# Expert routing with a fixed region of the row buffer for each expert, filled chunk by chunk

### What does this kernel compute?

```python
# layer 0, xn = layernorm(x): one expert of 8 for each token
top1 = argmax(xn @ gate_w.T + gate_b)
ffn0[token] = relu(xn @ w1[e].T + b1[e]) @ w2[e].T + b2[e]      # e = top1[token]
s = scan(h = h @ A + uB_t) @ C.T + D                            # the branch beside it
# layer 1, x1 = x + layernorm(attention(x)): two experts of 8 for each token
probs = softmax(x1 @ gate_w + gate_b); top_v, top_i = top_k(probs, 2)
ffn1[token] = sum over both of top_v * (gelu(x1 @ W1[e] + b1[e]) @ W2[e] + b2[e])
```

### Which lines change?

Each expert gets a region of 8192 + 256 rows of the buffer, so that a row's slot no longer depends on the counts of the experts ahead of it. Choice, counts, rank and scatter go by chunk in layer 0. The pad rows are written once, to a spare area behind the regions and to a buffer of pads; when all counts are known, SyncE copies 256 pads behind the last row of each region, at an address that it loads from a table. A second table has the first row of every tile, and the expert stage loads this into a register ahead of each row load. Layer 1 uses the same functions with all tiles in one chunk.

```diff
+REGION = TOKENS + SLOTS
+SPARE = EXPERTS * SLOTS
+ROWS = EXPERTS * REGION + SPARE
...
+def route(nc, link, t, r, c, n, counted, ready):
+
+    link.eng.wait_ge(counted, c + 1)
+    width = n * EXPERTS
+    by_tile = lambda x: x[:].rearrange("p b n -> p (b n)")[:, 0:width].rearrange("p (t e) -> p t e", e=EXPERTS)
+    by_expert = lambda x: x[:].rearrange("p b n -> p (b n)")[:, 0:width].rearrange("p (t e) -> p e t", e=EXPERTS)
+    total, upto, work = r["total"], r["upto"], r["work"]
+    tiles = slice(c * n, (c + 1) * n)
+    start = r["region"][:] if c == 0 else r["filled"][:]
+    link(nc.vector.tensor_copy(total[:], by_expert(r["ps_total"])))
+    link(nc.vector.tensor_tensor(total[:, :, 0], total[:, :, 0], start, ALU.add))
+    link(nc.vector.tensor_tensor_scan(upto[:].rearrange("p e t -> p (e t)"), r["restart"][:].rearrange("p e t -> p (e t)"),
+                                      total[:].rearrange("p e t -> p (e t)"), 0.0, ALU.mult, ALU.add))
+    link(nc.vector.tensor_copy(r["filled"][:], upto[:, :, n - 1]))
+    link(nc.vector.tensor_tensor(work[:], upto[:].rearrange("p e t -> p t e"), by_tile(r["ps_total"]), ALU.subtract))
+    link(nc.vector.tensor_tensor(work[:], work[:], by_tile(r["ps_rank"]), ALU.add))
+    link(nc.vector.tensor_tensor(work[:], work[:], r["chosen"][:, tiles, :], ALU.mult))
+    link(nc.vector.tensor_reduce(r["slot_f"][:], work[:], AX_X, ALU.add))
+    nc.vector.tensor_copy(r["slot"][:, tiles], r["slot_f"][:]).then_inc(ready, 1)
+    link.eng.wait_ge(ready, c + 1)
...
+def tile_table(nc, link, t, r, n_tiles, ready):
+
+    link(nc.vector.tensor_copy(r["ends"][:], r["filled"][0:1, :]))
+    link(nc.vector.tensor_tensor(r["count"][:], r["filled"][0:1, :], r["region"][0:1, :], ALU.subtract))
     link(nc.vector.tensor_scalar(r["count_i"][:], r["count"][:], float(SLOTS - 1), None, ALU.add))
     link(nc.vector.tensor_single_scalar(r["count_i"][:], r["count_i"][:], SLOTS.bit_length() - 1,
                                         ALU.arith_shift_right))
     link(nc.vector.tensor_copy(r["count"][:], r["count_i"][:]))
-    link(nc.vector.tensor_tensor_scan(r["last"][:], t["ones"][:, 0:EXPERTS], r["count"][:], 0.0,
+    link(nc.vector.tensor_tensor_scan(r["last"][:], t["ones"][0:1, 0:EXPERTS], r["count"][:], 0.0,
                                       ALU.mult, ALU.add))
-    link(nc.vector.tensor_tensor(r["base"][:], r["last"][:], r["count"][:], ALU.subtract))
-    link(nc.vector.tensor_scalar(r["base"][:], r["base"][:], float(SLOTS), None, ALU.mult))
-    link(nc.vector.tensor_tensor(r["upto"][:], r["upto"][:], over(r["base"][:], n, 1), ALU.add))
-    link(nc.vector.tensor_tensor(flat(r["upto"]), flat(r["upto"]), flat(r["chosen"]), ALU.mult))
-    link(nc.vector.tensor_reduce(r["slot_f"][:], r["upto"][:], AX_X, ALU.add))
-    link(nc.vector.tensor_copy(r["slot"][:], r["slot_f"][:]))
-
     link(nc.vector.tensor_tensor(r["ended"][:], over(t["tile_no"][0:1, 0:n_tiles], EXPERTS, 2),
-                                 over(r["last"][0:1, :], n_tiles, 1), ALU.is_ge))
+                                 over(r["last"][:], n_tiles, 1), ALU.is_ge))
     link(nc.vector.tensor_reduce(r["expert_f"][:], r["ended"][:], AX_X, ALU.add))
-    nc.vector.tensor_scalar(r["expert"][:], r["expert_f"][:], float(EXPERTS - 1), None,
-                            ALU.min).then_inc(ready, 1)
-
-
-def route_counts(nc, pe, t, r, n_assign, counted):
-
-    flat = r["chosen"][:].rearrange("p t e -> p (t e)")
-    for a in range(n_assign):
-        part = flat[:, a * 512:(a + 1) * 512]
-        nc.tensor.matmul(r["ps_rank"][:, a, :], t["before"][:], part, start=True, stop=True)
-        last = nc.tensor.matmul(r["ps_total"][:, a, :], t["ones"][:], part, start=True, stop=True)
+    link(nc.vector.tensor_tensor(r["ended"][:], r["ended"][:], over(r["count"][:], n_tiles, 1), ALU.mult))
+    link(nc.vector.tensor_reduce(r["within"][:], r["ended"][:], AX_X, ALU.add))
+    link(nc.vector.tensor_tensor(r["within"][:], t["tile_no"][0:1, 0:n_tiles], r["within"][:], ALU.subtract))
+    link(nc.vector.tensor_scalar(r["within"][:], r["within"][:], float(SLOTS), None, ALU.mult))
+    link(nc.vector.scalar_tensor_tensor(r["first"][:], r["expert_f"][:], float(REGION), r["within"][:], ALU.mult, ALU.add))
+    nc.vector.tensor_scalar(r["expert"][:], r["expert_f"][:], float(EXPERTS - 1), None, ALU.min).then_inc(ready, 1)
...
+def close_regions(sp, rows, pads, ends, closed):
+
+    for e in range(EXPERTS):
+        end = sp.value_load(ends[0:1, e:e + 1], min_val=0, max_val=EXPERTS * REGION - SLOTS)
+        sp.dma_start(rows[bass.ds(end, SLOTS), :], pads[e * SLOTS:(e + 1) * SLOTS, :]).then_inc(closed, 16)
...
-                for n, (name, q, place) in enumerate(pads):
-                    sp.wait_ge(pad_made, n + 1)
-                    sp.dma_start(d[name].rearrange("(q p) d -> p q d", p=P)[:, q:q + PAD, :], pad[n % 2][:])\
-                      .then_inc(padded[n % 2], 16)
+                sp.wait_ge(pad_made, 2)
+                for b in range(2):
+                    sp.dma_start(d[f"rows{b}"][EXPERTS * REGION:ROWS, :].rearrange("(q p) d -> p q d", p=P), pad[b][:])\
+                      .then_inc(padded, 16)
+                    sp.dma_start(d[f"pads{b}"].rearrange("(q p) d -> p q d", p=P), pad[b][:]).then_inc(padded, 16)
+                sp.wait_ge(padded, 16 * 4)
+                sp.wait_ge(listed, 1)
+                close_regions(sp, d["rows0"], d["pads0"], t["ends0"], closed)
+                sp.wait_ge(closed, 16 * EXPERTS)
...
-                pool.wait_ge(routed, 1)
-                for b in range(2):
-                    pool.wait_ge(padded[b], 16 * (len(pads) // 2))
-                for i in range(TILES):
-                    pool.indirect_dma_start(d["rows0"], bass.IndirectOffsetOnAxis(t["slot0"][:, i:i + 1], 0),
-                                            t["row"][:, i, :], None).then_inc(scattered, 16)
+                for c in range(CHUNKS):
+                    pool.wait_ge(routed, c + 1)
+                    for i in range(c * CT, (c + 1) * CT):
+                        pool.indirect_dma_start(d["rows0"], bass.IndirectOffsetOnAxis(t["slot0"][:, i:i + 1], 0),
+                                                t["row"][:, i, :], None).then_inc(scattered, 16)
...
+                def counts(c):
+                    pe.wait_ge(chosen_ready, c + 1)
+                    if c:
+                        pe.wait_ge(routed, c)
+                    route_counts(nc, pe, r, c, CT, counted)
...
+                    if g >= 4 and g % 4 == 1:
+                        counts(g // 4 - 1)
...
+                def choose(c):
+                    for q in range(4 * c, 4 * c + 4):
+                        logit(q)
+                    dve.wait_ge(g_ready, 4 * c + 4)
+                    q = slice(c * CT, (c + 1) * CT)
+                    first_of(nc, link, r["chosen"][:, q, :], logits[:, q, :], best[:, q], r["work"][:], t["rank8"][:], CT,
+                             chosen_ready, c + 1)
...
-                        for q in range(4 * c - 4, 4 * c):
-                            logit(q)
-                for q in range(GROUPS - 4, GROUPS):
-                    logit(q)
-                dve.wait_ge(g_ready, GROUPS)
-                first_of(nc, link, r["chosen"][:], logits[:], best[:], r["total"][:], t["rank8"][:], TILES,
-                         chosen_ready)
-
-                route(nc, dve, link, t, r, 1, n_tiles, counted, routed)
+                        choose(c - 1)
+                    if c > 1:
+                        route(nc, link, t, r, c - 2, CT, counted, routed)
+                choose(CHUNKS - 1)
+                for c in (CHUNKS - 2, CHUNKS - 1):
+                    route(nc, link, t, r, c, CT, counted, routed)
+                tile_table(nc, link, t, r, n_tiles, listed)
...
-                    sp.dma_start(xr[j][:], rows.rearrange("(n r p) d -> n p r d", p=P, r=2)[bass.ds(n, 1)]
-                                 .rearrange("o p r d -> p (o r) d")).then_inc(x_in[j], 16)
+                    start = sp.value_load(first[0:1, bass.ds(n, 1)], min_val=0, max_val=ROWS - SLOTS)
+                    sp.dma_start(xr[j][:], rows[bass.ds(start, SLOTS), :].rearrange("(r p) d -> p r d", p=P))\
+                      .then_inc(x_in[j], 16)
                     e = sp.value_load(expert[0:1, bass.ds(n, 1)], min_val=0, max_val=EXPERTS - 1)
...
+                close_regions(sp, d["rows1"], d["pads1"], t["ends1"], closed)
...
-        slots = expert_tiles(rows) * SLOTS
-        dram("rows" + tag, slots, ROW)
-        dram("outs" + tag, rows + slots, D)
+        dram("rows" + tag, ROWS, ROW)
+        dram("outs" + tag, rows + SPARE, D)
+        dram("pads" + tag, SPARE, ROW)
```

More of the change, by code:

```diff
@@ L165, in finish, with first_of @@
         last.then_inc(sem, 1)
-def first_of(nc, link, out, values, best, work, rank8, tiles, ready=None):
+def first_of(nc, link, out, values, best, work, rank8, tiles, ready=None, count=1):
```

(77 more changed lines are left out.)

### Where does the old version spend its time?

One profiled execution on the slowest core, in us unless ns is written; L12 is line 12 of the kernel. 1 busy time (PEld: TensorE's weight loads), 2 busy tenths in 40 slices (PEclk: granted clock), 3 DMA queues, 4 the chain that ended last, 5 costly groups with the idle time before them and its releaser, 6 DMA issues. The chain is left out here.

```text
span 2719.1 us, 60157 instructions
## 1 busy us (share of the span) xinstructions
PE 2191.0 (81%) x19568; PEld 1687.8 (62%) x19568; DVE 1790.6 (66%) x4466; ACT 1242.1 (46%) x3751; POOL 1098.0 (40%) x1326
## 2 busy tenths in 40 slices
PE   4908922499999999239999999999999998899910
PEld 4407922155555554137888888888888887898910
DVE  5605756377767775767777777777777775565658
ACT  1103322066656666115555555555555554555510
POOL 1174651122212220215666666533333333455534
PEclk9958965599979999669999999999999999999965
DMA  7616834545535551210000000000000000677774
GB/s 159 137 52 207 244 116 137 49 51 57 56 42 55 56 56 19 73 38 20 21 20 20 21 20 20 19 4 4 4 4 4 4 3 12 210 224 219 226 215 114
DMA packets 196485, 204.54 MB, mean 75 GB/s; under 512 B 18224, under 2 KB 160688, under 8 KB 196272
## 3 DMA queue, kind: packets, MB, share of 16 engines
q1 hardware_dynamic: 183088, 176.00, 29.7%
q0 software_dynamic: 13312, 27.49, 2.9%
HBM read 118.33 MB, written 59.15 MB: 65 GB/s over the span
## 5 line engine op out<-in xcount | busy, mean ns | idle before, releaser
L1629 POOL TENSOR_TENSOR a_prob<-a_prob,a_rec 128x256 f32<-128x256 f32 (+1 forms) x512 | 411.2, 821 | 515.6 <-DVE a_rec L1737 515.6
L1664 ACT ACTIVATE a_prob<-a_ps_s,a_nmax 128x128 f32<-128x128 f32 (+1 forms) x1024 | 415.7, 422 | 231.5 <-DVE a_nmax L1725 231.5
L1140 DVE TENSOR_REDUCE f_nmax<-f_ps_s 128x2 f32<-128x512 f32 x512 | 338.9, 689 | 138.8 <-PE f_ps_s L1214 135.0
L1066 ACT ACTIVATE f_prob<-f_ps_t 128x512 f32<-128x512 f32 x512 | 299.6, 602 | 212.7 <-PE f_ps_t L1223 209.3
L1804 PE MATMUL a_ps_s<-a_kT,a_qT 64*128 64x128 f32 (+1 forms) x2048 | 280.7, 372 | 0.0
L606 POOL DMA_INDIRECT scratch_outs<-y,places x224 | 231.1, 1032 | 86.6 <-issue 83.5
L1725 DVE TENSOR_REDUCE a_nmax<-a_ps_s 128x2 f32<-128x256 f32 (+1 forms) x512 | 260.1, 550 | 3.5 <-PE a_ps_s L1810 2.8
L1214 PE MATMUL f_ps_s<-f_ks,f_qs 65*128 65x256 bf16 x1024 | 209.8, 289 | 29.2 <-DVE f_nmax L1140 17.6
L635 ACT ACTIVATE w_hi<-w 128x512 fp32r<-128x512 f32 x112 | 70.7, 631 | 345.9 <-DMA w<-in_w 345.3
L1223 PE MATMUL f_ps_t<-f_qs,f_ks 68*128 68x256 bf16 x1024 | 204.0, 282 | 25.0 <-DMA f_qs<-f_mT 20.2
L1821 PE MATMUL a_ps_t<-ident,a_prob 128*128 128x128 f32 x1536 | 220.7, 280 | 3.3 <-ACT a_probT L1673 2.0
(11 more groups left out here) (231 smaller groups left out, 4826.7 us busy)
## 6 DMA issues: line engine op xcount, KB each, us to landing
w<-in_w SPq DMA_DIRECT2D x112, 578.0 KB, 4.2
scratch_rows<-pad SPq DMA_DIRECT2D x28, 520.0 KB
xr<-scratch_rows SPq DMA_DIRECT2D x112, 130.0 KB, 2.3
f_qs<-f_parts SPq DMA_DIRECT2D x192, 64.0 KB
f_ks<-f_parts SPq DMA_DIRECT2D x192, 64.0 KB
scratch_xnT<-xnT_b SPq DMA_DIRECT2D x16, 256.0 KB, 2.1
scratch_x_rows<-x SPq DMA_DIRECT2D x4, 1024.0 KB, 5.6
f_slab<-scratch_xnT SPq DMA_DIRECT2D x32, 128.0 KB, 2.1
```

Source lines behind the costliest of these rows:

```text
L1066: nc.scalar.activation(prob[g % 2][:, k, :], ps_t[h % 2][:], ACT.Exp).then_inc(exp_done, 1)
L1140: nc.vector.tensor_reduce(nmax[j % 2][:, :, h], ps_s[h % 2][:].rearrange("p (r k) -> p r k", r=2), AX_X, ALU.max, negate=True).then_inc(ma ...
L1629: last = nc.gpsimd.tensor_tensor(cols, cols, over(rec[p % 2][:, q, :], (q + 1) * P, 2), ALU.mult)
L1664: last = nc.scalar.activation(prob[p % 4][:, h, cols], ps_s[p % 2][:, h, cols], ACT.Exp, bias=nmax[p % 2][:, q, h:h + 1], accum_out=sums[p ...
```

### How fast was the old version?

| | us |
|---|---|
| median of 3 runs | 2699.77 (2688.14 to 2700.98) |
| profiled execution, its own time | 2720.85 |
| span of its profile | 2719.1 |
| first of 64 row scatters of layer 0 | 121.20 |
| first row load of the first expert stage | 209.10 |
| PE busy | 2191.0 (81%) |
| DVE busy | 1790.6 (66%) |
| ACT busy | 1242.1 (46%) |
| POOL busy | 1098.0 (40%) |

### What happened to the run time?

Change in run time: -1.4%.

| | before | changed |
|---|---|---|
| median of 4 runs, us | 2700.38 (2688.14 to 2718.37) | 2669.47 (2661.02 to 2674.15) |
| profiled execution, its own time | 2720.85 | 2674.15 |
| span of its profile | 2719.1 | 2672.4 |
| DMA packets | 196485, 204.54 MB | 176134, 196.03 MB |

The ratio is 0.9861, with a 95% interval of 0.9822 to 0.9901. Ten more runs of the changed kernel, beside 25 of the kernel before on the same chip, gave 2677.13 against 2701.07 us, a ratio of 0.9907 (0.9866 to 0.9948). The ratios leave out one slow run of these ten, 2712.87 us, which the median of ten has in it (2676.51 us without it).

The account below looks back on a forecast made before the run. The front stage was taken as bound by GpSimd's queue of 64 row scatters, started only after routing and all 28 pad transfers. Sum: 2699.8 - 59 + 30 + 1 = 2672 us; predicted 2670 us, range 2638 to 2700.

Parts of the forecast that it names:

- Step 1: Front stage: chunk 0 scatters once its choice and rank are done, first expert load near 149 us; gain about 59 us.
- The forecast of the new start: Front stage: with chunk 0 scattered once its choice and rank are done, scatters start at 60 to 62 us.
- Step 2: Front stage: VectorE's recurrence ends perhaps 5 us later than before, still just ahead of the scatters' end.
- Step 3: Second expert stage: register load makes the two-tile loop 0.85 us longer, 0.42 us a tile, about 30 us over 72 tiles.
- the queue of the first expert stage has room for the load: First expert stage: the queue has slack when a register load is added ahead of each row load.
- Step 4: Layer 1: its larger rank tables add 1 us.

### Why the sum came out: one loop priced too high, one gain read from a single execution

**The cause of the measured gain.** The 64 row scatters of layer 0, 1.26 us each on GpSimd's queue, ended the front stage before and end it now. They started at 121 us in the profile of the kernel before, behind 28 pad transfers, and at 61 us with the change. The gain has two halves, no wait for the pads and scatters by chunk, and each was measured in a kernel of its own. With the old kernel's scatters merely let past the unfinished pads, they start at 86 us and the kernel gets 38 us faster (2682.7 against 2720.3 us, interval 21 to 50). This short edit alone is worth about as much as the whole change, whose medians gained 31 and 24 us: it pays nothing in the second expert stage (270.2 us, against 290.2 with the change). With the change in place but the scatters held back until all chunks are ranked, they start at 90 us, and the kernel is 30 us slower than the changed one (2707.5 against 2677.1 us). The Trainium skill says in "DMA: Bandwidth & Descriptors", section "SWDGE vs HWDGE vs iDMA", that software on GpSimd computes the descriptors of such transfers. The traces show that each takes 0.96 us on GpSimd and follows the one before after 0.30 us, whether pads are under way or not; what GpSimd does in this time they do not show.

**Step 1, the gain of the front stage, forecast at 59 us.** In the two profiles that were first compared it was 58.2 us (209.1 to 150.9 us at the first row load), almost to the letter. But the old figure came from one execution, and the pad transfers that it hung on took 83.4, 79.7 and 70.6 us from the first issue to the last in three executions. The old front stage reached the first row load at 209.1, 205.4 and 196.4 us, on average 203.6; the new one, free of the pads, at 150.9, 148.0 and 150.3 us (the last with the register load moved, which changes nothing in this stage), on average 149.7. So the gain is rather 54 us, and 45 to 61 us depending on which two executions are set side by side. The forecast of the new start held: scatters from 60 to 62 us were forecast, and they started at 60.9, 59.1 and 61.1 us.

**Step 2, the recurrence, forecast to end perhaps 5 us later and still ahead of the scatters.** It ended at 145.5 us instead of 134.8, so 10.7 us later, and behind the last scatter's issue at 142.0 us. Of the delay, 6.9 us are two waits of TensorE in the middle of its gates, as read from the trace and not tested by a run: chunk 1's counts reuse the PSUM (TensorE's result memory) of chunk 0's and so wait for VectorE's rank of chunk 0, and the turns of the next tiles stand behind them; chunk 2's do the same. The changed kernel's timeline on PE shows both:

```profile
60.71 0.46 PE L244 MATMUL ps_rank<-chosen,before 128*128 128x128 f32 x2 [3.44 <-DVE slot L205]
...
74.20 0.46 PE L244 MATMUL ps_rank<-chosen,before 128*128 128x128 f32 x2 [3.44 <-DVE slot L205]
```

It cost some 1.1 us at the most: from the end of the last scatter's issue to the first row load 8.9, 7.8 and 8.2 us passed in the three profiles with scatters by chunk, and 7.8 us with the scatters held back, where the recurrence was long done. But it leaves no room: in the third of these profiles the recurrence ended at 149.3 us, 1.0 us before the first row load, so scatters that end sooner would find the recurrence in their place.

**Step 3, the register load in the second expert stage, forecast at 30 us.** This term was mis-sized: the stage became 17.8 us longer in the first pair of profiles, and 19 us on the mean of two each (271.0 to 290.2 us). The mechanism is the one forecast. One register load more in the old kernel, with nothing else changed, cost 18.1 us (2719.2 against 2701.1 us, interval 9 to 31). The new load moved ahead of the waits brought the stage from 290.6 back to 267.1 us, and the kernel from 2677.1 to 2660.3 us. The forecast took the gap between row load and weight load, less the issue, as the price of a register load, 0.85 us. That gap also holds instructions that stood ahead of the row load already. Behind the waits, the new load delayed the row load by 0.63 us (from 0.27 to 0.90 us behind the output), and about 0.1 us of the loop was given back on its other legs. So the loop of two tiles grew from 7.70 to 8.23 us, which is 0.26 us a tile and not 0.42; over 72 tiles, 19 us. That the queue of the first expert stage has room for the load was right: 242.5 and 241.5 us against 242.7 and 239.9 us.

What the 0.63 us consist of stands in the changed kernel's trace, by the line of the new load: duration in ns, least, median and longest, then the time of the first and last.

```profile
L622 SPq FUSED_REGOPS  x208: 51/152/166, 150.5 to 2533.1; - x104
L622 SPq TENSOR_LOAD <-first x112: 262/270/484, 150.2 to 2532.8; - x112
L622 SPq SEQ_ASSERT  x112: 18/18/23, 150.7 to 2533.3; - x112
```

The load itself takes 0.27 us; a register operation of 0.15 us, the check of the bounds that the program gives, and the gaps between them make up the rest.

The Trainium skill, "Runtime: NRT & Kernel Launch", section "Instruction fetch mechanics", puts `TENSOR_LOAD` at about 200 ns a register. Taken as the price of the whole step, that would be 0.1 us a tile or 7 us in all, an estimate from that page. The instruction alone is near it here, 0.27 us; the 0.63 us that the whole step delays the row load decide.

**Step 4, the rest, forecast at 1 us.** The stretch that leads into the second expert stage grew by 1.5 us (27.9 to 29.3 in the first pair, 27.8 to 29.5 in the second), which has the same register loads in it: with one more register load in the old kernel it took 29.3 us. The last stretch grew by 0.7 us. The routing of layer 1 stayed within its scatter (132.9 and 133.7 us against 133.8).

**The sum.** 54 us gained, less 19, 1.5 and 0.7 us, is 33 us; measured were 31 and 24 us. That the forecast of 2670 us met the 2669.5 us is luck in part: the gain was put 5 us too high and the cost 11 us too high, with opposite signs, and the runs scatter by more than the 6 us that are left. The first two profiles differ by 46.7 us, more than the medians: 7.3 of them are the small attention, whose code the change leaves alone and which took 615.3 to 632.8 us over all profiles, and 4.3 are mostly the slow pads of that one execution of the kernel before (58.2 against 53.9 us).

### What carries over to other kernels?

Look for the queue that is the last one running in a stage, here GpSimd's scatters, and ask what it truly has to wait for: letting go the wait for pads, most of them of another layer, brought the first row load forward by 31 us (205.4 to 174.4), as much as the chunks did (178.5 to 148.0). A register load that decides an address belongs ahead of the waits for buffers, not behind them; where it lies in the loop that bounds a stage, it is paid once per turn of the loop, here 0.53 us for two tiles. When you read its price off a gap between two issues, take only the instructions that the load adds. Before a wait on bulk transfers is put into a sum at its value in one trace, look at how it moves between executions.

### What did the runs show of the hardware?

The same 28 transfers of pads, 128 x 8 rows of 520 bytes each, took from 70.6 to 83.4 us from first to last issue in three executions of the same front stage, and 78.2 to 91.4 us from the first issue to the first scatter, which waits for the last landing. Over the latter times their 14.9 MB make 163 to 191 GB/s, an estimate, as other transfers ran beside them. GpSimd's row scatters kept to 0.96 us plus 0.30 us, but for a few of up to 1.2 us, in all executions, beside busy pads and beside VectorE's work. A load of one register on SyncE's queue took 0.27 us (median of 112), and with the instructions that come with it delayed the DMA behind it by 0.63 us. Stretches with the same code differ in how steady they are: the causal attention took 1075.2 to 1075.7 us in all eight profiles at a granted clock of 0.99, the small attention 615.3 us at a granted clock of 0.93 and up to 632.8 us at 0.90.
